# Chunk transitions of a delta-rule scan: head sums and lane spread on TensorE with constant selectors, and a reordered first stretch

## Chip, cores and metric

One Trainium2 chip, all 8 NeuronCores, one launch. The time is that of the slowest core, in microseconds (us). Each core computes the scan of its batch element itself; only the last blocks share rows among the four cores of a batch.

## What is computed

Input: `hidden` (2, 1024, 128) and weights. Output: four residual blocks, each behind a layer norm: block A (a gated recurrence), a feed-forward block with attention and four experts, block B (a Fourier-domain mixer), the feed-forward block again. The change is in block A alone:

```
q, k, v = silu(depthwise conv of 4 taps of hidden @ W_ctrl), 16 heads of 8; q, k normalised
per token and head:  pred  = S^T k
                     S     = alpha * S + beta * k (v - pred)^T        (S is 8 x 8)
                     read  = S^T q
vec = u * rotate(vec @ W_block) + (1 - u) * cand                      (a linear recurrence)
out = (concat(rmsnorm(read), rmsnorm(vec)) @ W_out + b) * sigmoid(gate)
```

## The kernel before

**Tiling.** The 1024 tokens are 8 segments of 128, each of 8 chunks of 16 tokens (64 chunks). A lane (partition) in the prepared data is a segment and a head. Within a chunk the recurrence is solved in closed form from decayed products of pairs of tokens (`LA` between keys, `PA` between query and key); between chunks a state of 8 x 8 per head is carried by one 8 x 8 transition (the "map") and one added term per chunk.

**First stretch, to about 83 us.** `convolved` (L683) makes keys, then queries, then values. VectorE multiplies pairs of keys (`pair_products`, L553, three groups of pairs), TensorE sums them over a head's channels (`head_sums`, L669), VectorE decays them into `LA` (`decayed_pairs`, L1198), multiplies the keys into `ZK` (L1212, in PSUM) and solves 15 steps of two instructions (L1218, L1219). POOL makes the query products (L1507 on), then `VX` (L1513) and `QD` (L1516). TensorE turns weights, values and keys (`turned`, L698; `WX`, `VX`, `KX`), ScalarE copies them to token order (`to_tokens`, L929; `keys_to_tokens`, L935). `w_consts` (L1555 to L1561) and three scales (L1195) are constants of later parts, put here on VectorE behind the key products.

**The maps.** `maps_of_segment` (L768) fills a bank with 32 matmuls: for one segment 8 chunks, twice (transition and added term), with rows of four heads by 8. Only one of the four heads in a row block is meant, so they are masked with `head_in_four` (ScalarE, `masked_maps`, L1010; VectorE for segment 0, L1250) and summed over the four (VectorE, `maps_summed`, L1252). VectorE then spreads the sum by `lane_in_head` (`maps_spread`, L1261), and one matmul with `same_head` (`steps_of_segment`, L781) brings row i of each head's map to all 8 lanes of the head.

**The loop.** One order written out by hand, 100 iterations on VectorE (L1355): iteration n has chunk step n (`step`, L1279: multiply L1286, reduce L1289; needs the steps bank of its segment), at c == 1 and 2 of a segment the sums and the spread of the next, at c == 2 the turn of the last segment's states (L1273), tree inputs of the `vec` recurrence up to n == 18, and from `READS_FROM` on one of 64 read pieces (`read_piece`, L1316: products L1326 and L1329 with rates `RB`, reductions L1333 and L1336). ScalarE runs a matching order (from L1089): states masked by head (L1025), placed (L1035), next maps masked at c == 6, reads moved (L1042), keys masked per chunk (L1007), operands staged (L1053 to L1055). TensorE's is L821 on: steps, next maps, reads of the segment two back (L795, L799). Every engine runs its instructions in order, waiting at semaphores. POOL solves the pair rates in the meantime (`solve_rates`, L1417, once `PA` and `LA` are whole), SP stores them and loads them back spread over lanes (`rates_in`, L641; later ones on ScalarE's queue), then POOL folds and unfolds the tree of `vec`. Behind the loop come norms (L842), rates, vector products (L874) and the projection, and at about 192 us the next block.

```
            for g in range(1, SEG + 1):
                if g < SEG:
                    steps_of_segment(g)
                if g + 1 < SEG:
                    maps_of_segment(g + 1)
```

## Time and profile before

| | us |
|---|---|
| median of 3 runs (463.58 to 465.7) | 463.96 |
| the profiled execution | 466.08 |
| its span, slowest core (core 1; others 455.8 to 460.8) | 464.0 |
| busy in the span: TensorE / VectorE / ScalarE / POOL | 348.3 / 315.5 / 265.8 / 209.1 |
| first chunk step (VectorE) | 83.42 |
| last read piece ends | 184.47 |

All times in the text are from the start of the span of core 1. PE is TensorE's matmul side, PEld its weight loads, DVE VectorE, ACT ScalarE, POOL GpSimd, SP the sync engine. A clock of 1.00 is 2.4 GHz, 0.50 is 1.2 GHz; values between are a mean of the two over a stretch. An fp32 matmul is recorded as two instructions, so "x8" for plain matmuls is four of the program's.

### The profile page before, as it was taken

What the parts mean: (1) busy time and instruction counts of PE and PEld (TensorE: products, weight loads), DVE (VectorE), ACT (ScalarE), POOL (GpSimd) and SP (SyncE); (2) the same over time, 40 slices, a digit from 0 to 9 for tenths busy, and PEclk for the clock granted to TensorE, in tenths of its full rate; (3) what the DMA queues carried; (4) which work ended last, traced back from release to release, by engine and by line L of the source; (5) the groups of instructions that cost most, each with busy time, mean ns of one, the idle gap of its engine ahead of it and who ended that gap; (6) DMA issues with size and microseconds to landing.
All of it is one profiled execution on the core that took longest, in us unless ns stands there. A gap on an engine that the chain in (4) does not pass through costs nothing.

```text
span 464.0 us, 6905 instructions; the slowest of 8 cores (455.8 to 464.0 us)
## 1 busy us (share of the span) xinstructions
PE 348.3 (75%) x2404; PEld 201.2 (43%) x2404; DVE 315.5 (68%) x749; ACT 265.8 (57%) x525; POOL 209.1 (45%) x284
## 2 busy tenths in 40 slices
PE   4989766744766689743869999799997777648676
PEld 1434345422633689521212222256655464624355
DVE  6668994999788979787264874557237867524644
ACT  1397618633765445374859999765444306358551
POOL 9357970799997893302854444400000220225400
PEclk9999865956866556795679999999999889559969
DMA  7011126400534574014743000000000000581000
GB/s 178 21 47 47 47 45 118 144 2 0 183 91 93 148 197 109 0 57 139 226 130 86 2 1 1 1 0 1 0 2 0 1 0 1 170 195 34 1 2 11
DMA packets 26976, 29.36 MB, mean 63 GB/s; under 512 B 3133, under 2 KB 23229, under 8 KB 26814
## 3 DMA queue, kind: packets, MB, share of 16 engines
q1 hardware_dynamic: 24780, 21.62, 17.5%
q10 hardware_dynamic: 2162, 7.31, 6.5%
q8 instruction: 19, 0.31, 0.3%
q14 instruction: 15, 0.12, 0.1%
HBM read 18.92 MB, written 7.34 MB: 57 GB/s over the span
## 4 chain that ended last, share of the span: by engine, by line
PE 35%; DVE 22%; ACT 19%; issue 8%; DMA 6%; POOL 6%; SPq 3%; ACTq 0%; POOLq 0%; DVEq 0%
ACT PX L2309 7%; PE PS L2154 5%; POOL PAIR L563 4%; PE PS L2147 4%; PE PS L694 3%; PE PS L2173 3%; PE PS L2135 3%; DMA qs_d<-QP 3%; ACT LQK L1035 2%; PE PS L2107 2%; DVE VW L1286 2%; PE PS L2045 2%; DVE VW L1289 2%; SPq L2006 2%; PE PS L1603 1%
## 5 line engine op out<-in xcount | busy, mean ns | idle before, releaser
L2309 ACT ACTIVATE PX<-PS 128x1024 f32<-128x1024 f32 (+3 forms) x112 | 85.8, 923 | 18.8 <-PE PS L2107 18.7
L2028 POOL TENSOR_TENSOR PX<-PX,maskf 128x256 f32<-128x256 f32 (+1 forms) x48 | 43.3, 925 | 40.7 <-ACT PX L2309 40.6
L2135 PE MATMUL PS<-PX,VA 128*32 128x512 f32 (+9 forms) x640 | 55.6, 440 | 3.7 <-POOL PX L2028 3.7
L2107 PE MATMUL PS<-QS,KS 64*128 64x512 bf16 (+9 forms) x320 | 38.5, 315 | 19.0 <-DMA QS<-MT 12.9
L2107 PEld LDWEIGHTS PS<-QS,KS 64*128 64x128 bf16 x320 | 12.2, 97 | 62.8 <-ACT PX L2309 32.5
L2473 DVE RECIPROCAL DEN<-DEN 128x512 f32<-128x512 f32 (+1 forms) x12 | 33.8, 2820 | 0.4
L784 PE MATMUL PS<-PRD,same_head 128*128 128x512 f32 x16 | 13.3, 929 | 26.5 <-DVE PRD L1265 26.5
L2472 DVE LOAD_MASK_SELECT DEN<-PS x12 | 0.2, 14 | 46.6 <-PE PS L2135 46.4
L1797 POOL TENSOR_TENSOR TKV<-QKF,VF 128x260 f32<-128x260 f32 x1 | 1.2, 1207 | 66.1 <-DVE QKF L1740 66.1
L1035 ACT ACTIVATE LQK<-PRD 32x256 f32<-32x256 f32 x32 | 13.3, 414 | 28.3 <-DVE PRD L1273 28.0
L2147 PE MATMUL PS<-HT,fw 128*128 128x512 f32 (+1 forms) x54 | 23.5, 580 | 2.2 <-ACT HT L511 1.8
L2028 POOL TENSOR_TENSOR PX<-PX,mask_own 128x128 f32<-128x128 f32 x32 | 14.5, 468 | 20.2 <-ACT PX L2309 19.5
L2135 PEld LDWEIGHTS PS<-PX,VA 128*32 128x32 f32 x640 | 14.2, 112 | 20.8 <-POOL PX L2028 10.3
L1422 POOL TENSOR_TENSOR XL<-PA,LA 128x120 f32<-128x120 f32 (+7 forms) x15 | 15.7, 1044 | 14.0 <-DVE PA L1203 12.9
L694 PE MATMUL PS<-HT,CWT 128*128 128x512 f32 (+3 forms) x48 | 21.9, 611 | 0.0
L2020 POOL TENSOR_TENSOR VA<-QKV,rrms 128x256 f32<-128x256 f32 x8 | 5.7, 745 | 35.9 <-DVE rrms L2410 35.9
L563 POOL TENSOR_TENSOR PAIR<-CY 128x1024 f32<-128x1024 f32 (+15 forms) x16 | 20.5, 1315 | 3.2 <-ACT CY L926 3.2
L799 PEld LDWEIGHTS PS<-QW,LQK 128*128 128x128 f32 x128 | 21.8, 256 | 0.0
L2525 DVE SCALAR_TENSOR_TENSOR X<-PS,wts,X 128x96 f32<-128x96 f32 x32 | 9.5, 316 | 17.9 <-PE PS L2173 17.3
L799 PE MATMUL PS<-QW,LQK 128*128 128x32 f32 x128 | 21.2, 319 | 0.0
L1423 POOL TENSOR_TENSOR PA<-PA,XL 128x120 f32<-128x120 f32 (+7 forms) x15 | 15.5, 1034 | 1.2
L2147 PEld LDWEIGHTS PS<-HT,fw 128*128 128x128 f32 x54 | 11.2, 219 | 11.0 <-issue 5.7
(367 smaller groups left out, 919.9 us busy)
## 6 DMA issues: line engine op xcount, KB each, us to landing
RB<-rates_d ACTq DMA_DIRECT2D x13, 512.0 KB, 5.7
KS<-ks_d SPq DMA_DIRECT2D x8, 256.0 KB
RB<-rates_d SPq DMA_DIRECT2D x3, 512.0 KB, 8.3
ks_d<-QP SPq DMA_DIRECT2D x4, 384.0 KB, 2.7
QS<-qs_d SPq DMA_DIRECT2D x10, 126.0 KB
LQK<-CY SPq DMA_DIRECT2D x16, 64.0 KB, 2.6
rates_d<-PA SPq DMA_DIRECT2D x1, 1024.0 KB, 4.0
ks_d<-QP SPq DMA_DIRECT2D x4, 256.0 KB, 2.7
```

Of the source, the lines that this page charges most:

```text
L563: last = eng.tensor_tensor(to[:, :, first[s]:first[s] + C - later], side[:, :, later:C], bcast(keys[:, :, s], 2, C - later), ALU.mult)
L694: last = pe.matmul(PS[:, k, skip:CH], CWT[:, 4 * n + j, :], HT[:, t + skip - back_by:t + CH - back_by], start=(j == 3), stop=True, skip_gr ...
L799: last = pe.matmul(to, SB[:, 1 - g % 2, HALF * u + i], QW[:, :, tokens(g * NC + HALF * u + i)], start=False, stop=True, skip_group_check=True)
L1035: last = act.activation(SB[at, 1 - g % 2, :, at], TURNED[at].rearrange("p (c x) -> p c x", c=NC), ACT.Copy)
L1422: link(eng.tensor_tensor(pv, bcast(PA[:, :, r:C, r], 3, r), bcast(LA[:, :, r, 0:r], 2, n), ALU.mult))
L2028: pool.tensor_tensor(block, block, bcast(L.mask[:], 1, 2 * halves), ALU.mult).then_inc(L.probs_masked, 1)
L2107: last = pe.matmul(PS[:, 2 * (u % DEPTH) + side, at:at + w - c0], KS[rows, pair, kt * P:(kt + 1) * P], QS[rows, pair, qc * w + c0:(qc + 1) ...
L2135: last = pe.matmul(PS[32 * h:32 * h + 32, SCORES_BANKS + it % 2, c0:w], VA[g][:, kt, h, :], px[:, i % 2, at:at + w - c0], start=(kt == 0), ...
L2147: last = pe.matmul(PS[:, bank + m, 0:w], fw[:, col + m * P:col + (m + 1) * P], HT[:, c * CH:c * CH + w], start=True, stop=True)
L2154: last = pe.matmul(PS[:, bank + m, 0:w], fmid[:, first + k, m * P:(m + 1) * P], h, start=(k == 0), stop=(k == len(parts) - 1))
L2309: act.activation(tile(PX[u % PDEPTH][:]), tile(PS[:, k:k + 2, :]), ACT.Exp).then_inc(L.probs_ready, 1)
L2473: link(v.reciprocal(DEN[:, 0:w], DEN[:, 0:w]))
```

## The change

TensorE sums the masked heads: `head_rows` holds four 128 x 128 selectors (the identity, rows kept where the head is h of four), made once by ScalarE, and four accumulating matmuls of 128 columns put the sum into the map bank itself. ScalarE (VectorE for segment 0) only copies the unmasked maps to SBUF before (`move_maps`) and the two halves of the sum after (`move_sums`). The spread over the lanes is in eight selectors `lane_rows` (`same_head` with the rows of lane i), made once by ScalarE, and `steps_of_segment` becomes eight matmuls of 64 columns. VectorE has neither sums nor spread in the loop, and reads start at iteration 32, so the loop has 96.

In the first stretch banks and some SBUF places are given out anew; the keys are multiplied before the decays; `KX` is copied half by ScalarE, half by VectorE; all own decays (`PA`) are made before the key masks; the masks of both halves go before the `KT` copies; `w_consts` and the scales go behind them; on ScalarE the scaling of `fw` goes behind the weights' turn; POOL makes `VX` before its third product group; the squared sums are made ahead of the own sums, in a bank of their own.

```diff
-        READS_FROM = 36
+        READS_FROM = 32
         PIECES = 4 * HALVES_N
         VEC_PIECE = 52
         MASKS_AT = 6
 
-        PAIR_BANK, SS_BANK, MEAN_BANK = 5, 4, 4
-        WEIGHT_TURN, VALUE_TURN, KEY_TURN = (4, 6), (2, 2), (2, 5)
-        MAP_BANK, STEP_BANK, READ_BANK, STAGE_BANK = (0, 1), (2, 3), (4, 5), (6, 7)
-        SPREAD_BANK, NORM_BANK, RES_BANK = (4, 4, 2), (2, 2, 4), 0
+        KEY_SUMS, OWN_SUMS, SS_BANK, SSQ_BANK, MEAN_BANK = (5, 6, 7), (4, 5, 6), 4, 3, 4
+        WEIGHT_TURN, VALUE_TURN, KEY_TURN = (4, 6), (2, 6), (2, 0)
+        MAP_BANK, STEP_BANK, READ_BANK, STAGE_BANK = (6, 7), (2, 3), (4, 5), (0, 1)
+        SPREAD_BANK, NORM_BANK, RES_BANK = (4, 4, 2), (2, 2, 4), 6
         RATES_PIECE, NORM_PIECE = 49, 56
...
             turned(WX, 1, WEIGHT_TURN[1])
-            pe.wait_ge(tokens_ready, 2)
+            banks.all_read()
+            pe.wait_ge(squared, 3)
+            for g in range(SEG):
+                last = pe.matmul(PS[:, SSQ_BANK, g * H:(g + 1) * H], CSQ[:, g * ST:(g + 1) * ST], pick[:, H:2 * H],
+                                 start=True, stop=True)
+            last.then_inc(pair_full, 1)
+            pe.wait_ge(tokens_ready, 1)
             pair_group_summed(0, True)
             pair_group_summed(1, True)
-            pe.wait_ge(squared, 3)
-            for g in range(SEG):
-                last = pe.matmul(PS[:, SS_BANK, g * H:(g + 1) * H], CSQ[:, g * ST:(g + 1) * ST], pick[:, H:2 * H],
-                                 start=True, stop=True)
-            last.then_inc(pair_full, 1)
-            banks.all_read()
             pe.wait_ge(pool_scaled, POOL_VX)
+            pe.wait_ge(tokens_ready, 3)
             turned(VX, 0, VALUE_TURN[0])
-            pe.wait_ge(tokens_ready, 4)
             turned(VX, 1, VALUE_TURN[1])
             pe.wait_ge(tokens_ready, 5)
-            pe.wait_ge(kx_ready, 1)
+            pair_group_summed(2, True)
+            pe.wait_ge(kx_ready, 2)
             turned(KX, 0, KEY_TURN[0])
-            pe.wait_ge(kx_ready, 2)
-            pe.wait_ge(pa_copied, PAIR_GROUPS[1][-1] + 1)
             turned(KX, 1, KEY_TURN[1])
...
+            def sums_of_segment(g):
+                pe.wait_ge(maps_moved, g + 1)
+                for h in range(ROWS // HD):
+                    last = pe.matmul(PS[:, MAP_BANK[g % 2], 0:2 * NC * HD], head_rows[:, h], MAPS[:, :, h],
+                                     start=(h == 0), stop=(h == ROWS // HD - 1))
+                last.then_inc(maps_summed, 1)
             def steps_of_segment(g):
 
                 pe.wait_ge(maps_ready, g + 1)
-                pe.matmul(PS[:, STEP_BANK[g % 2], :], same_head[:], LANE_MAPS.rearrange("p i c -> p (i c)"),
-                          start=True, stop=True).then_inc(steps_full, 1)
+                for i in range(HD):
+                    last = pe.matmul(PS[:, STEP_BANK[g % 2], i * NC * HD:(i + 1) * NC * HD], lane_rows[:, i],
+                                     SUMS[:, g % 2], start=True, stop=True)
+                last.then_inc(steps_full, 1)
...
-            pe.wait_ge(kt_ready, 3)
+            pe.wait_ge(kt_ready, 2)
+            pe.wait_ge(pa_copied, C)
             maps_of_segment(0)
-            pair_group_summed(2, True)
+            sums_of_segment(0)
             maps_of_segment(1)
             steps_of_segment(0)
-            pe.wait_ge(pa_copied, C)
+            sums_of_segment(1)
             for g in range(NCH):
...
                 if g > 1:
                     reads_of_segment(g - 2)
+                if g + 1 < SEG:
+                    sums_of_segment(g + 1)
             reads_of_segment(SEG - 1)
...
-            act.wait_ge(w_loaded, W_LOADED)
-            act.activation(fw[:, 0:3 * D], fw[:, 0:3 * D], ACT.Copy, scale=fn[:, 0:1])
-            act.activation(fw[:, 3 * D:], fw[:, 3 * D:], ACT.Copy, scale=fn[:, 1:2]).then_inc(fw_ready, 1)
             convolved(2)
             to_tokens(1, WT, 0, WEIGHT_TURN[0])
             to_tokens(2, WT, 1, WEIGHT_TURN[1])
             act.wait_ge(pair_full, SSQ_FULL)
-            act.activation(SSQ[:].rearrange("p g h -> p (g h)"), PS[:, SS_BANK, 0:SEG * H], ACT.Copy,
+            act.activation(SSQ[:].rearrange("p g h -> p (g h)"), PS[:, SSQ_BANK, 0:SEG * H], ACT.Copy,
                            scale=HD * A_EPS).then_inc(tokens_ready, 1)
+            act.wait_ge(w_loaded, W_LOADED)
+            act.activation(fw[:, 0:3 * D], fw[:, 0:3 * D], ACT.Copy, scale=fn[:, 0:1])
+            act.activation(fw[:, 3 * D:], fw[:, 3 * D:], ACT.Copy, scale=fn[:, 1:2]).then_inc(fw_ready, 1)
+            act.wait_ge(lanes_loaded[2], 16 * SEG)
+            for h in range(ROWS // HD):
+                act.activation(head_rows[:, h], ident[:], ACT.Copy, scale=head_in_four[:, h:h + 1])
             to_tokens(3, VT, 0, VALUE_TURN[0])
             to_tokens(4, VT, 1, VALUE_TURN[1])
-            for u in range(2):
-                act.wait_ge(keys_stage, KEYS_SOLVED)
-                act.activation(KX[:, :, u * HALF:(u + 1) * HALF, 0:C],
-                               ZK[:, u * ST // 2:(u + 1) * ST // 2].rearrange("p (c s) d -> p d c s", s=C),
-                               ACT.Copy).then_inc(kx_ready, 1)
+            for i in range(HD):
+                act.activation(lane_rows[:, i], same_head[:], ACT.Copy, scale=lane_in_head[:, i:i + 1])
+            act.wait_ge(keys_stage, KEYS_SOLVED)
+            act.activation(KX[:, :, 0:HALF, 0:C], ZK[:, 0:ST // 2].rearrange("p (c s) d -> p d c s", s=C),
+                           ACT.Copy).then_inc(kx_ready, 1)
+            first_keys(0)
+            first_keys(1)
             keys_to_tokens(0)
             keys_to_tokens(1)
...
-            def masked_maps(g):
-                act.wait_ge(maps_ready, g)
+            def move_maps(g):
+                act.wait_ge(maps_summed, g)
                 act.wait_ge(maps_full, g + 1)
-                src = PS[:, MAP_BANK[g % 2], :].rearrange("p (n h x) -> p n h x", n=2 * NC, x=HD)
-                for h in range(ROWS // HD):
-                    last = act.activation(MASKED[:, :, h], src[:, :, h], ACT.Copy, scale=head_in_four[:, h:h + 1])
-                last.then_inc(maps_masked, 1)
+                act.activation(MAPS.rearrange("p n h x -> p (n h x)"), PS[:, MAP_BANK[g % 2], :], ACT.Copy
+                               ).then_inc(maps_moved, 1)
+            def move_sums(g):
+                act.wait_ge(maps_summed, g + 1)
+                if g > 1:
+                    act.wait_ge(state_made, NC * (g - 1) + 1)
+                    act.wait_ge(steps_full, g - 1)
+                act.activation(SUMS[:, g % 2], PS[:, MAP_BANK[g % 2], 0:NC * HD], ACT.Copy)
+                act.activation(STEPS[:, g % 2, :, :, HD],
+                               PS[:, MAP_BANK[g % 2], NC * HD:2 * NC * HD].rearrange("p (c x) -> p c x", x=HD),
+                               ACT.Copy).then_inc(maps_ready, 1)
...
                 if c == 0 and 1 <= g <= SEG:
                     states_by_head(g - 1)
+                    if g + 1 < SEG:
+                        move_sums(g + 1)
...
                 if c == MASKS_AT and g + 2 < SEG:
-                    masked_maps(g + 2)
+                    move_maps(g + 2)
...
             pair_products(v, 2, False, kk_prod)
-            w_consts(v, link)
-            v.wait_ge(a_late, LATE_LOADED)
-            for i in range(3):
-                v.tensor_scalar(awout[:, i], awout[:, i], asm[:, S_RMS + i:S_RMS + i + 1], None,
-                                ALU.mult).then_inc(wout_ready, 1)
+            v.wait_ge(pool_scaled, POOL_RATED)
+            v.wait_ge(lanes_loaded[1], 16 * SEG)
+            v.wait_ge(kk_prod, len(PAIR_GROUPS))
+            link(v.tensor_tensor(ZK.rearrange("p (c s) d -> p c s d", s=C), KD.rearrange("p d (c s) -> p c s d", s=C),
+                                 bcast(GAM[:, :, C, 1:C + 1], 3, HD), ALU.mult))
...
-                if s == 6:
-                    v.wait_ge(pair_full, OWN_FULL[0])
-                    decayed_pairs(0, True, PA, pa_copied)
-            v.wait_ge(pair_full, OWN_FULL[1])
-            decayed_pairs(1, True, PA, pa_copied)
+            v.wait_ge(keys_stage, KEYS_SOLVED)
+            v.tensor_copy(KX[:, :, HALF:NC, 0:C], ZK[:, ST // 2:ST].rearrange("p (c s) d -> p d c s", s=C)
+                          ).then_inc(kx_ready, 1)
+            for i in range(len(PAIR_GROUPS)):
+                v.wait_ge(pair_full, OWN_FULL[i])
+                decayed_pairs(i, True, PA, pa_copied)
...
+            w_consts(v, link)
+            v.wait_ge(a_late, LATE_LOADED)
+            for i in range(3):
+                v.tensor_scalar(awout[:, i], awout[:, i], asm[:, S_RMS + i:S_RMS + i + 1], None,
+                                ALU.mult).then_inc(wout_ready, 1)
+            v.wait_ge(tokens_ready, 6)
...
-            def first_masked():
-                g = 0
-                v.wait_ge(maps_full, g + 1)
-                src = PS[:, MAP_BANK[g % 2], :].rearrange("p (n h x) -> p n h x", n=2 * NC, x=HD)
-                link(v.tensor_tensor(MASKED, src, bcast(bcast(head_in_four[:], 1, 2 * NC), 3, HD), ALU.mult))
-            def maps_summed(g):
-                if g:
-                    v.wait_ge(maps_masked, g)
-                to = PS[:, STEP_BANK[g % 2], 0:NC * HD].rearrange("p (c x) -> p c x", c=NC)
-                by_head = MASKED.rearrange("p n h x -> p n x h")
-                link.open(v.tensor_reduce(to, by_head[:, 0:NC], AX.X, ALU.add))
-                link(v.tensor_reduce(STEPS[:, g % 2, :, :, HD], by_head[:, NC:2 * NC], AX.X, ALU.add))
-            def maps_spread(g):
-                if g:
-                    v.wait_ge(steps_full, g)
-                v.tensor_tensor(LANE_MAPS, bcast(PS[:, STEP_BANK[g % 2], 0:NC * HD], 1, HD),
-                                bcast(lane_in_head[:], 2, NC * HD), ALU.mult).then_inc(maps_ready, 1)
+            def first_moved():
+                v.wait_ge(maps_full, 1)
+                v.tensor_copy(MAPS.rearrange("p n h x -> p (n h x)"), PS[:, MAP_BANK[0], :]).then_inc(maps_moved, 1)
+                v.wait_ge(maps_summed, 1)
+                v.tensor_copy(SUMS[:, 0], PS[:, MAP_BANK[0], 0:NC * HD])
+                v.tensor_copy(STEPS[:, 0, :, :, HD],
+                              PS[:, MAP_BANK[0], NC * HD:2 * NC * HD].rearrange("p (c x) -> p c x", x=HD)
+                              ).then_inc(maps_ready, 1)
...
-            first_masked()
-            maps_summed(0)
-            maps_spread(0)
-            v.wait_ge(pair_full, OWN_FULL[2])
-            decayed_pairs(2, True, PA, pa_copied)
+            first_moved()
             for n in range(READS_FROM + PIECES):
                 g, c = divmod(n, NC)
                 if n < CHUNKS - 1:
                     step(n)
-                if g + 1 < SEG:
-                    if c == 1:
-                        maps_summed(g + 1)
-                    if c == 2:
-                        maps_spread(g + 1)
                 if n == 7:
...
-            for i in range(1, len(PAIR_GROUPS)):
-                pool.wait_ge(pair_full, 2 + i)
-                pair_products(pool, i, True, qk_prod)
+            pool.wait_ge(pair_full, 3)
+            pair_products(pool, 1, True, qk_prod)
             pool.wait_ge(lanes_scaled, LANES_RK)
             pool.wait_ge(lanes_loaded[2], 16 * SEG)
             pool.tensor_tensor(VX[:, :, :, 0:C], VD[:].rearrange("p d (c s) -> p d c s", s=C),
                                bcast(RK[:].rearrange("p (c s) -> p c s", s=C), 1, HD), ALU.mult).then_inc(pool_scaled, 1)
+            pool.wait_ge(pair_full, 4)
+            pair_products(pool, 2, True, qk_prod)
```

## Rows read from the trace of the kernel before

**Rows 1.** Stretches of the loop; columns: busy time of each engine, clock, DMA.

```profile
core 1: us, PE busy (x) PEld busy (x) DVE busy (x) ACT busy (x) POOL busy (x), PEclk, DMA share, GB/s
...
117.10:123.62 6.52, 5.50 (x58) 4.39 (x58) 5.59 (x20) 4.71 (x16) 6.52 (x2) 0.90 0.47 179
...
134.92:144.79 9.87, 6.40 (x54) 4.31 (x54) 8.84 (x29) 5.37 (x22) 9.01 (x16) 0.65 0.45 107
144.79:154.64 9.85, 5.72 (x20) 4.17 (x20) 8.82 (x29) 4.04 (x16) 6.38 (x34) 0.55 0.40 94
154.64:161.64 7.00, 3.33 (x16) 3.23 (x17) 6.08 (x21) 3.61 (x15) 6.00 (x22) 0.50 0.51 118
161.64:184.47 22.83, 20.28 (x128) 19.59 (x127) 19.46 (x44) 11.12 (x44) 15.86 (x14) 0.53 0.65 165
sum 101.05, PE 67.15 PEld 52.51 DVE 88.37 ACT 53.77 POOL 86.08; mean PE 7.46 PEld 5.83 DVE 9.82 ACT 5.97 POOL 9.56
```

**Rows 2.** Waits from 83.4 us on: total, times, longest.

```profile
ACT LQK L1035 <- DVE PRD L1273: 28.0, 8, 7.2
...
PE PS L784 <- DVE PRD L1265: 26.5, 6, 9.0
...
DVE PRA L1326 <- ACT PRB L1055: 5.2, 5, 1.6
```

**Rows 3.** VectorE's groups in the loop: busy, mean ns, idle before.

```profile
L1265 DVE TENSOR_TENSOR PRD<-PS,lane_in_head 128x512 f32<-128x512 f32 x7 | 4.8, 680 | 0.0
...
L1258 DVE TENSOR_REDUCE PS<-VW 128x64 f32<-128x256 f32 x7 | 4.2, 604 | 1.8 <-ACT VW L1016 1.8
L1259 DVE TENSOR_REDUCE VW<-VW 128x64 f32<-128x256 f32 x7 | 4.2, 600 | 0.0
```

**Rows 4.** VectorE in order of time, first stretch: start, us, what, idle before.

```profile
37.36 0.70 DVE L1557 TENSOR_TENSOR fqk<-fqk 128x8 f32<-128x8 f32 x1
...
39.59 0.85 DVE L1203 TENSOR_TENSOR LA<-PS,GAM 128x120 f32<-128x120 f32 x3
41.72 2.05 DVE L1203 TENSOR_TENSOR LA<-PS,GAM 128x96 f32<-128x96 f32 x12 [1.28 <-PE PS L675]
43.68 3.17 DVE L1212 TENSOR_TENSOR PS<-LQK,GAM 128x1024 f32<-128x1024 f32 x1
...
69.25 0.23 DVE L1219 TENSOR_TENSOR PS<-PS,PRD 128x64 f32<-128x64 f32 x1
...
83.42 0.22 DVE L1286 TENSOR_TENSOR VW<-PS,VW 128x64 f32<-128x64 f32 x1
```

**Rows 5.** TensorE in order of time, first stretch.

```profile
72.72 3.65 PE L701 MATMUL PS<-ident,KX 128*128 128x128 f32 x16 [2.61 <-ACT KX L995]
77.54 1.08 PE L777 MATMUL PS<-KM,WT 128*32 128x128 f32 x16 [1.17 <-ACT KM L940]
```

**Rows 6.** TensorE in order of time, two rounds of the loop.

```profile
120.77 1.13 PE L784 MATMUL PS<-PRD,same_head 128*128 128x512 f32 x2 [0.68 <-DVE PRD L1265]
...
124.65 0.98 PE L799 MATMUL PS<-QW,LQK 128*128 128x32 f32 x8
...
148.06 2.07 PE L784 MATMUL PS<-PRD,same_head 128*128 128x512 f32 x2 [3.46 <-DVE PRD L1265]
151.00 0.76 PE L795 MATMUL PS<-back,VT 128*128 128x128 f32 x2 [0.87 <-ACT QW L1042]
...
153.69 1.75 PE L799 MATMUL PS<-QW,LQK 128*128 128x32 f32 x8
```

**Rows 7.** ScalarE's groups in the loop.

```profile
L1035 ACT ACTIVATE LQK<-PRD 32x256 f32<-32x256 f32 x28 | 11.6, 414 | 27.3 <-DVE PRD L1273 27.0
...
L1016 ACT ACTIVATE VW<-PS,head_in_four 128x128 f32<-128x128 f32 x25 | 7.1, 363 | 1.4 <-PE PS L777 1.4
```

**Rows 8.** POOL in order of time: first and last of the 30 of its solve.

```profile
83.37 0.40 POOL L1422 TENSOR_TENSOR XL<-PA,LA 128x120 f32<-128x120 f32 x1 [12.88 <-DVE PA L1203]
...
116.31 0.51 POOL L1423 TENSOR_TENSOR PA<-PA,XL 128x120 f32<-128x120 f32 x1
```

**Rows 9.** DMA issues of the loop: KB each, us to landing.

```profile
RB<-rates_d SPq DMA_DIRECT2D x3, 512.0 KB, 8.3
rates_d<-PA SPq DMA_DIRECT2D x1, 1024.0 KB, 4.0
```

33 lines of the change are left out of this document (17 added, 16 removed).

## The prediction

> **What bounds it now.** I read the stretch table first, then the waits, then the engines' order of time. From 83.4 us, the first chunk step, to 184.5 us, the end of the last read piece, VectorE is the engine that seldom rests: it works 8.84 of 9.87 us in the segment from 134.92 and 88.37 of the 101.05 us of the nine stretches [rows 1]. The waits of that stretch say the same from the other side: ScalarE waits 28.0 us for VectorE's transpose, TensorE 26.5 us for VectorE's spread of the maps; in return VectorE waits 5.2 us for ScalarE's staging [rows 2] and 1.8 us for its masked maps [rows 3]. The stretch is a list of 100 iterations on VectorE, so what leaves that list shortens it, until another engine's own list is longer. This is the place to look, more than the engines' shares over the span.
>
> Before it lies the first stretch, whose chain goes key solve, keys turned, maps of segment 0, first step at 83.42 us [rows 4, 5]. I sum against the profiled execution, 466.08 us with a span of 464.0; the median of the runs is 463.96 us, 2.1 us under it, so a time of mine is that execution's result less 2.1. A measurement of this kernel tells about 0.5% (2.3 us) from no change.
>
> **Part 1, the loop on VectorE.** In segments 1 to 7 the change takes away the two head sums (604 and 600 ns) and the spread (680 ns), seven of each [rows 3]. In the order of time instructions overlap a little, so one set takes about 1.74 us of VectorE's list: 7 x 1.74 = 12.2 us. The 1.8 us of waiting for masked maps goes too [rows 3], as no sum is left on VectorE to wait. Together 14.0 us. The reads begin at iteration 32 instead of 36: the same 64 pieces and 63 steps, in 96 iterations instead of 100, which is no work less: nothing, as long as states, staging and rates come in time for it.
>
> **Part 2, what TensorE gets for it.** Per segment one matmul of 512 columns with one selector becomes eight of 64 columns with eight selectors, and four of 128 columns are added. The old one takes 1.13 us at the 2.4 GHz clock and 2.07 at 1.2 [rows 6]. The price of a 64-column matmul with its own weights is not in the trace. From below: four of 32 columns take 0.98 us at the full clock and 1.75 at the half one [rows 6], 0.245 and 0.44 each. From above: 128 columns, a quarter of the 512, 0.28 and 0.52. I take the lower end, as 32 columns cost nearly as much as 128 already, which says that loading sets it: 2.0 us full, 3.5 half (upper ends 2.2 and 4.1). The four sums of 128 columns: 1.1 and 2.1 us.
>
> The Trainium skill (TensorE: Matmul & The Clock Gate, "LDWEIGHTS (loading the stationary operand)") says that a load's time goes with the number of stationary columns, 128 / 1.2 GHz = 107 ns, however few columns then stream; it speaks against this split, and by it, with the two passes that each fp32 matmul shows here, eight loads would be an estimated 1.7 us instead of my 2.0. The rows' near-equal price for 32 and 128 columns agrees.
>
> TensorE and ScalarE now form a ring that can't be shortened by waiting less: sums (1.1) - ScalarE's two small copies and hand-offs (0.5) - steps (2.0) - maps of the next segment (1.3 with the hand-off) - reads (2.4: two halves of 0.98 and what runs ahead of each) [rows 6] - next sums. That is 7.3 us a round at the full clock. At the half clock: 2.1 + 0.6 + 3.5 + 1.9 (two groups of 16, the first 1.08, overlapping) + 4.4 (from 151.00 to 155.44) = 12.5 us [rows 5, 6]. VectorE's own segment, with read pieces, is 9.87 - 1.74 = 8.1 us [rows 1], its 0.7 us wait for staging kept. So at the full clock VectorE stays the bound and at the half clock TensorE is.
>
> ScalarE: four masked copies a segment (363 ns busy each, 1.1 us together) [rows 7] become one 512-column copy and two small ones, about 1.0 us. Nothing either way.
>
> **Part 3, the short segment.** Segment 3 has steps alone: 8 x 0.52 plus the transpose, 4.6 us where 6.52 stood [rows 1]. It begins at 82.4 (part 4) + 33.7 (from 83.42 to 117.10) - 3 x 1.74 = 110.9. There the ring binds even at the full clock, and TensorE comes to it cold, from idling through the inputs of the tree. It starts its round at 105.2, 1.6 us into segment 2: steps at the half clock 3.5, maps 1.1, reads 2.5, sums 1.1, to 113.4. ScalarE waits for that, then copies 0.5, places the states 1.7 (four copies of 414 ns) [rows 7], moves reads 0.4, masks keys 1.7, stages 0.6: to 118.3. The steps of segment 4 are ready at 115.9, and VectorE could take the first piece at 115.6. So the first piece is 2.7 us late: +2.7 (0 if TensorE is warm and the order of ScalarE covered, 8 if the half clock holds, which is the first rival).
>
> **Part 4, the first stretch.** VectorE multiplies the keys (3.17 us, from 43.68) before the decays instead of behind; the constants that stood at 37.36 go behind the keys' turning. The decays still end at 43.8, as their second and third group wait for TensorE [rows 4]; the solve then starts there instead of at 46.9. It ran to 69.48 with 0.8 us of own decays inside; now 21.8 us, to 65.6: -3.9. ScalarE's eight lane selectors (at most 0.36 us each) stand just ahead of its key copy and end at 66.2; TensorE's third own sum ends at 67.0; the keys turn in 3.65 us from there instead of 72.72; both first masks go ahead of the KT copies; the maps start at 71.7 instead of 77.54 [rows 5]: -5.8 us. Then most is given back. VectorE has two KT copies (about 1.1 each), the constants and the three scales (37.36 to 39.59, 2.2) [rows 4] in front of the first move, so it moves the maps at 75.7 though they are full at 73.6. Then copy 0.7, sums 2.1 (TensorE has just idled), copies 0.4, maps of segment 1 (1.9, queued ahead), steps 2.0 to 3.5. First step at 82.4, with the clock rising in between as it did here about 81; 80.6 if full throughout, 85 if half throughout. Against 83.42: -1.0 (-2.8 to +1.6). The third decay group that stood between maps and first step is within that.
>
> **Moved queues.** POOL puts VX before the third product group; VX waits for the value loads (about 55.3), and the group ends about 65, covered by the value turns; the solve on POOL waits for the last own decay, at 69.8 instead of 83.3. It takes 33.4 us (83.37 to 116.82) [rows 8], so to 103.2; storing 4.0 and loading 8.3 us [rows 9] gives rates at 115.5, before the first piece at about 118.3. If that cover of 2.8 us is gone, each us late is a us lost. SP starts its QW loads 8 us earlier, on idle DMA. POOL's tree waits for VectorE's inputs, then ends near 169 instead of 178: no bound.
>
> **Part 5, the tail.** From the last step's stretch on (161.64) TensorE works 20.28 of 22.83 us at clock 0.53 beside VectorE's 19.46 [rows 1]. Both move with the state chain, so nothing is gained or lost: TensorE's end lies 21.8 us behind the start of that stretch, VectorE's about 22.8. What follows 192 us is unchanged.
>
> **Sum:** -1.0 (start) - 12.2 - 1.8 (VectorE's list and waits) + 2.7 (short segment) = -12.3 us: 466.1 - 12.3 - 2.1 = 451.7 us.
>
> **Rivals.** *The ring at the half clock (slower).* The trace grants 0.65 and 0.55 in the two segments from 134.92 on and 0.53 behind 161.64 [rows 1]. If the ring runs at 1.2 GHz throughout, each of segments 4 to 6 takes 12.5 us and segment 4 starts at 121 (117.1 plus 0.6 and 3.5): 121 + 3 x 12.5 + 7.0 (154.64 to 161.64, the segment without sums) = 165.5 against 161.64, 3.9 us late: 468 us. It decides from a mean round of 11.2 us. For it: the reads are loads with little streaming, and behind 161.64 TensorE was nearly always busy and stayed low. Against: with maps in the round, continuous work brought 0.90 in the stretch from 117.10 [rows 1], and the low segments had idle before the steps (TensorE's 26.5 us) [rows 2], which the denser ring takes away. 7%; no change, at a mean round near 11, 6%.
>
> The Trainium skill (TensorE: Matmul & The Clock Gate, "What's actually happening") says that the clock is low by default and activity releases it; by that rule a ring that saturates at 1.2 GHz lifts itself out, and the time would be the forecast's. The stretch with clock 0.90 agrees; the tail from 161.64 speaks against it.
>
> *The ring partly low.* Rounds of about 10 us, half of them at the low clock: three segments 2 us longer than forecast: 457.5 us; rates coming late on POOL give up to 3 us of the same sign, 455. For it: the alternating clock of these segments. 20%.
>
> *More is gained.* First step at 80.6 and staging covered: -2.8 - 14.0 + 0.5 = -16.3: 447.5 us. Needs a warm TensorE from 65 us on. 12%.
>
> *The freed time is only waited away.* That is the first rival's mean round of 11: the sums leave VectorE and come back as waits for steps.
>
> **Numbers.** Forecast 55% (449 to 454.5), partly low 20% (454.5 to 460), more 12%, same 6%, slower 7%. Range 446.5 to 460, leaving the two last and a little of the others out. Faster by over 0.5% 0.87, within 0.06, slower 0.07.
>
> **What would show it.** Right: first step between 81 and 84 us; maps of segment 0 near 72; no reduce of 256 elements on VectorE in the loop; a segment with pieces 8 to 8.5 us; eight 64-column matmuls in about 2 us at clock 1.0; POOL's solve starting near 70. Wrong: VectorE waiting for the steps (TensorE) at each segment's head, with rounds of 10 us or more; waits for rate loads at the first pieces; TensorE's tail growing past 22 us behind the last steps, as VectorE comes earlier to the roots and the squared sums of the vectors and waits there.

## The result, and the profile of the changed kernel

The changed kernel is slower: 468.94 us (median of 20 runs, 462.75 to 471.43) against 464.37 for the kernel before (20 runs on the same chip). The ratio is 1.0082, with a 95% interval from 1.0053 to 1.0111. Forecast were 451.7 us and a range of 446.5 to 460. The ratios leave out runs with a disturbed die and runs far above a kernel's fastest, so where cores at a low clock come and go, a ratio can be kinder than the medians, which count every run.

The profiled run took 471.43 us. The first view is the list of cores (span, mean granted clock of TensorE):

```profile
core 0: 453.7 us, clock 0.835
core 1: 469.6 us, clock 0.811
core 2: 459.4 us, clock 0.844
core 3: 466.5 us, clock 0.809
core 4: 465.0 us, clock 0.809
core 5: 453.7 us, clock 0.838
core 6: 467.2 us, clock 0.813
core 7: 457.0 us, clock 0.839
```

Read it before anything else. Cores of one program on like data lie 16 us apart: four near 467 us at clock 0.81, four between 454 and 459 at 0.84. The chip's time is that of its slowest core. Over the 20 runs, 160 core spans, the middle one is 458.7 us, and 31 are above 463. In 28 runs of the kernel before, taken beside the first four experiments, the middle one of 224 is 458.8, and 21 are above 463. So a typical core gained nothing, and the slowest of eight lost. The median over runs of the slowest span is 467.1 us against 462.9. In 17 of the 20 runs at least one core is above 463, now one and now another; the profiled run, with four, is the slowest of the twenty.

Where each core stands can be read from VectorE's order of time: when the first step of each segment starts. Segments 0 to 7, in us, with the end of the last read piece (read off for each core; not a view of the profile):

```
                 seg 0    1      2      3      4      5      6      7    end
before, core 1    83.4   94.1  108.2  117.1  123.6  134.2  144.1  153.9  184.5
changed, core 1   85.7   99.3  108.6  115.4  123.3  137.2  149.5  161.8  191.9
changed, core 0   84.1   97.5  106.9  113.6  121.8  132.7  140.8  148.9  179.0
changed, core 2   86.8   99.8  109.2  116.0  120.7  130.6  138.7  146.8  183.1
```

Cores 3, 4 and 6 look like core 1 (rounds, from one segment's start to the next, of 13.9, 12.3 and 12.3 us in segments 4 to 6). Core 5 has 13.9, 9.8 and 8.1, and cores 0, 2 and 7 have 8.1 in segments 5 and 6. The granted clock of each core says more: all but core 2 fell to 0.50 between 113 and 116 us. Cores 0 and 7 were back at 1.00 after 10 us and core 5 after 24, while cores 1, 3, 4 and 6 stayed at 0.50 for 75 us. Core 7 came back in a stretch in which TensorE never rested:

```profile
core 7: us, PE busy (x) PEld busy (x) DVE busy (x) ACT busy (x) POOL busy (x), PEclk, DMA share, GB/s
...
122.00:126.00 4.00, 4.00 (x38) 3.81 (x41) 1.04 (x5) 3.18 (x11) 3.84 (x3) 0.50 0.00 0
126.00:130.00 4.00, 4.00 (x44) 3.46 (x36) 2.65 (x9) 1.54 (x5) 3.92 (x3) 0.91 0.00 0
```

The stretch table of cores 1 and 2, cut at the same times:

```profile
core 1: us, PE busy (x) PEld busy (x) DVE busy (x) ACT busy (x) POOL busy (x), PEclk, DMA share, GB/s
85.70:99.30 13.60, 13.60 (x54) 9.47 (x57) 8.65 (x23) 4.47 (x9) 12.59 (x13) 0.55 0.02 5
...
115.40:123.30 7.90, 7.41 (x38) 7.00 (x41) 3.92 (x17) 5.76 (x19) 7.82 (x3) 0.50 0.09 22
123.30:137.20 13.90, 13.41 (x108) 12.25 (x108) 7.25 (x25) 6.69 (x26) 13.27 (x12) 0.50 0.14 39
137.20:149.50 12.30, 11.81 (x84) 10.92 (x76) 7.15 (x26) 4.84 (x19) 6.44 (x24) 0.50 0.31 86
149.50:161.80 12.30, 11.81 (x61) 11.32 (x53) 7.15 (x26) 5.85 (x23) 9.91 (x42) 0.50 0.33 91
```

```profile
core 2: us, PE busy (x) PEld busy (x) DVE busy (x) ACT busy (x) POOL busy (x), PEclk, DMA share, GB/s
...
115.40:123.30 7.90, 7.41 (x88) 6.94 (x87) 5.47 (x24) 7.52 (x26) 7.82 (x3) 1.00 0.22 60
123.30:137.20 13.90, 12.26 (x151) 11.31 (x150) 11.81 (x42) 10.63 (x41) 13.27 (x11) 1.00 0.39 113
```

On core 1 the roles of [rows 1] have changed places: TensorE works 11.81 of 12.30 us at 0.50, and VectorE only 7.15. In the same time core 2 has TensorE at 1.00 and VectorE at 11.81 of 13.90. The same ring of waits, at two clocks. TensorE's order of time on core 1 shows both ends of the fall:

```profile
109.42 2.00 PE L795 MATMUL PS<-PRD,lane_rows 128*128 128x64 f32 x16 [0.49 <-ACT VW L1046]
...
113.92 0.46 PE L807 MATMUL PS<-back,VT 128*128 128x128 f32 x2 [1.49 <-ACT QW L1073]
114.22 0.98 PE L811 MATMUL PS<-QW,LQK 128*128 128x32 f32 x8
...
115.51 1.76 PE L811 MATMUL PS<-QW,LQK 128*128 128x32 f32 x8
117.08 2.05 PE L787 MATMUL PS<-VW,head_rows 128*128 128x128 f32 x8
119.62 3.68 PE L795 MATMUL PS<-PRD,lane_rows 128*128 128x64 f32 x16 [0.49 <-ACT VW L1046]
```

The eight 64-column matmuls take 2.00 us at the full clock and 3.68 at the half one; the four sums 1.14 and 2.05 (full-clock value from the same lines of other rounds). Core 2 has this order with the same rests of 0.49 and 1.49 us, some 0.6 us later, and stays at 1.00 until 142 us, where the half clock of the tail begins on it (in the kernel before at 146).

The other loss lies in front. The same view of core 1, first stretch:

```profile
73.23 0.65 PE L779 MATMUL PS<-KM,VT 128*32 128x128 f32 x16
78.09 2.08 PE L787 MATMUL PS<-VW,head_rows 128*128 128x128 f32 x8 [4.21 <-DVE VW L1285]
...
81.96 3.68 PE L795 MATMUL PS<-PRD,lane_rows 128*128 128x64 f32 x16
...
87.38 2.07 PE L825 MATMUL PS<-abog,ones 1*128 1x512 f32 x2
...
96.54 2.63 PE L795 MATMUL PS<-PRD,lane_rows 128*128 128x64 f32 x16
99.09 0.65 PE L779 MATMUL PS<-KM,WT 128*32 128x128 f32 x16
```

The maps of segment 0 are done at 73.9. TensorE then waits 4.21 us for VectorE's move, which stands behind the constants (its three awout scales alone run from 75.28 to 77.43, 2.15 us; in the kernel before they took 0.67, from 39.00). When it comes back, all it does runs at the half clock, up to the steps of segment 1 at 96.5: those stand in its queue behind 9 us of gate and mean matmuls, and VectorE waits for them until 99.3, where it began segment 1 at 94.1 before.

One gain is larger than its term in the sum. VectorE makes the inputs of the tree in segments 0 to 2, and one of them reads, before (first line) and in the changed kernel (the two others), all on core 1:

```profile
105.82 0.84 DVE L1312 TENSOR_SCALAR TRA<-RB,asm 128x512 f32<-128x512 f32 x1
```

```profile
90.85 0.83 DVE L1336 TENSOR_SCALAR TRA<-RB,asm 128x512 f32<-128x512 f32 x1
...
106.91 0.48 DVE L1336 TENSOR_SCALAR TRA<-RB,asm 128x512 f32<-128x512 f32 x1
```

POOL solves the rates from 83.4 to 116.8 us before, and from 70.1 to 100.4 now. The instruction takes 0.83 or 0.84 us in that time and 0.48 behind it, and the ten inputs in segments 1 and 2 take 7.1 us together instead of 10.5. So these two segments last 16.1 us instead of 23.0, where sums and spread account for 3.5. The slow awout scales fall in the time of the solve too. That POOL's work is what slows VectorE is read from the times alone; no run here takes one without the other.

The waits of core 2 from 85 us on say what a core with fast rounds does with its time:

```profile
DVE vss L1397 <- PE PS L889: 7.0, 1, 7.0
...
PE PS L889 <- POOL XL L1550: 5.6, 1, 5.6
```

Behind the last step VectorE stands 7.0 us for the squared sums of the vectors, and these wait for POOL's tree, whose multiply L1550 ends at 172.3.

### The profile page after: what moved, and what is told of

The parts are those of the page before. It is cut to its first block, busy times and chain, and to the rows that moved or that the text cites. A ratio compares the mean times of both kernels' runs of the same rounds, so it can differ in the third digit from the quotient of the medians.

```text
span 469.6 us, 7241 instructions; the slowest of 8 cores (453.7 to 469.6 us)
## 1 busy us (share of the span) xinstructions
PE 375.6 (80%) x2580; PEld 236.4 (50%) x2580; DVE 299.2 (64%) x728; ACT 267.0 (57%) x529; POOL 204.5 (44%) x284
## 4 chain that ended last, share of the span: by engine, by line
PE 49%; DVE 16%; ACT 13%; issue 7%; DMA 6%; SPq 4%; POOL 4%; ACTq 0%; POOLq 0%; DVEq 0%
ACT PX L2325 6%; PE PS L2170 5%; PE PS L697 5%; PE PS L2163 4%; PE PS L795 4%; PE PS L811 3%; PE PS L2189 3%; PE PS L2151 3%; PE PS L787 2%; DMA qs_d<-QP 2%; PE PS L2123 2%; PE PS L779 2%; DMA X<-x 2%; POOL PAIR L566 2%; PE PS L889 1%
## 5 line engine op out<-in xcount | busy, mean ns | idle before, releaser
L795 PE MATMUL PS<-PRD,lane_rows 128*128 128x64 f32 x128 | 25.0, 377 | 2.9 <-ACT VW L1046 2.9
L795 PEld LDWEIGHTS PS<-PRD,lane_rows 128*128 128x128 f32 x128 | 24.0, 287 | 5.5 <-ACT VW L1046 4.5
L811 PEld LDWEIGHTS PS<-QW,LQK 128*128 128x128 f32 x128 | 26.7, 307 | 0.0
L811 PE MATMUL PS<-QW,LQK 128*128 128x32 f32 x128 | 25.7, 361 | 0.0
L1310 DVE TENSOR_TENSOR VW<-PS,VW 128x64 f32<-128x64 f32 x63 | 13.7, 218 | 10.6 <-PE PS L795 9.6
L566 POOL TENSOR_TENSOR PAIR<-CY 128x1024 f32<-128x1024 f32 (+15 forms) x16 | 18.9, 1224 | 3.1 <-ACT CY L941 3.1
L787 PE MATMUL PS<-VW,head_rows 128*128 128x128 f32 x64 | 14.6, 400 | 5.0 <-DVE VW L1285 4.2
L1350 DVE TENSOR_TENSOR PRA<-RB,PS 128x256 f32<-128x256 f32 x16 | 6.6, 414 | 17.8 <-ACT PRB L1086 17.5
```

The source lines that it names most:

```text
L566: last = eng.tensor_tensor(to[:, :, first[s]:first[s] + C - later], side[:, :, later:C], bcast(keys[:, :, s], 2, C - later), ALU.mult)
L787: last = pe.matmul(PS[:, MAP_BANK[g % 2], 0:2 * NC * HD], head_rows[:, h], MAPS[:, :, h], start=(h == 0), stop=(h == ROWS // HD - 1))
L795: last = pe.matmul(PS[:, STEP_BANK[g % 2], i * NC * HD:(i + 1) * NC * HD], lane_rows[:, i], SUMS[:, g % 2], start=True, stop=True)
L811: last = pe.matmul(to, SB[:, 1 - g % 2, HALF * u + i], QW[:, :, tokens(g * NC + HALF * u + i)], start=False, stop=True, skip_group_check=True)
```

## The experiments

Every kernel was timed beside the kernel before, on the same chip. The second column has the median, the number of runs and the longest of them. "Low" counts the cores of its one profiled run that needed at least 1 us more than the kernel's usual round in segment 5 or 6.

| kernel | median us (runs, longest) | ratio to before (95%) | first step | low |
|---|---|---|---|---|
| the change | 468.9 (20, 471.4) | 1.0082 (1.0053 to 1.0111) | 84.1 to 87.2 | 5 |
| e1 constants late | 462.0 (10, 467.8) | 0.9905 (0.9862 to 0.9947) | 78.6 to 81.0 | 5 |
| e2 steps twice | 466.1 (10, 499.6) | 1.0018 (0.9983 to 1.0053) | 85.4 to 90.8 | 0 |
| e3 filler | 464.3 (10, 478.3) | 0.9986 (0.9946 to 1.0027) | 84.5 to 87.9 | 0 |
| e4 stretch only | 460.5 (7, 475.7) | 0.9930 (0.9891 to 0.9970) | 80.3 to 83.3 | 0 |
| e5 late, filler | 455.3 (6, 457.7) | 0.9775 (0.9721 to 0.9829) | 77.9 to 82.0 | 0 |
| e6 stretch, late | 458.5 (7, 475.0) | 0.9867 (0.9820 to 0.9914) | 79.7 to 80.8 | 0 |
| e7 stretch, reads from 32 | 461.8 (12, 467.5) | 0.9946 (0.9909 to 0.9982) | 80.9 to 83.5 | 0 |
| e8 spread back | 459.4 (6, 464.9) | 0.9851 (0.9790 to 0.9912) | 83.1 to 85.7 | 0 |
| e9 warm gap | 464.2 (12, 478.2) | 0.9979 (0.9941 to 1.0018) | 80.6 to 83.6 | 3 |
| e10 late, spread back | 460.2 (13, 464.8) | 0.9895 (0.9854 to 0.9936) | 79.6 to 82.0 | 2, part |
| e11 filler once, late | 466.1 (14, 473.2) | 0.9902 (0.9847 to 0.9958) | 78.1 to 81.5 | 4 |
| e12 short tree | 456.2 (6, 467.9) | 0.9767 (0.9705 to 0.9830) | 79.0 to 81.6 | 0 |
| e13 sums between, late | 460.6 (13, 482.5) | 0.9877 (0.9834 to 0.9920) | 78.2 to 80.1 | 1 |
| e14 filler elsewhere, late | 455.0 (6, 462.6) | 0.9777 (0.9737 to 0.9818) | 78.7 to 82.1 | 2 |

**The first stretch.** e1 takes the constants out of the way:

```diff
-            w_consts(v, link)
-            v.wait_ge(a_late, LATE_LOADED)
-            for i in range(3):
-                v.tensor_scalar(awout[:, i], awout[:, i], asm[:, S_RMS + i:S_RMS + i + 1], None,
-                                ALU.mult).then_inc(wout_ready, 1)
...
             first_moved()
+            w_consts(v, link)
+            v.wait_ge(a_late, LATE_LOADED)
...
             for n in range(READS_FROM + PIECES):
```

> The changed kernel with the constants and the three scales moved on VectorE from in front of the first move of maps to behind first_moved(), where VectorE waits for the steps. Theory A (two causes: a late and cold start, and rounds of TensorE that run on each core either at the full clock, 8.1 us, or at the half clock, 12.3 us, the slowest core setting the time): the first move at 74 instead of 77.4, TensorE idle under 1.5 us before the sums instead of 4.2, the gate matmuls at clock 1.0, first step at 79 to 81 instead of 85.7, second segment begun near 90 instead of 99.3; every core 6 to 9 us shorter in its own mode of rounds, so 460 to 463 us if some core still has half-clock rounds, 452 to 455 if none has. Rival B (only the rounds cost, the start is covered by the tree inputs on VectorE): under 2 us of difference.

The first step came at 78.6 to 81.0 us and segment 1 began at 88.7 to 91.1 instead of 97.4 to 100.7. The time fell by 1.8%. Of 80 core spans the middle one is 449.9 us, 8.8 less than in the change, yet the slowest of a run's eight is 460.2: five cores still had slow rounds. Fast and slow cores are now plain side by side, with last read pieces at 173.2 and 185.4.

e9 leaves the constants and fills TensorE's wait instead:

```diff
             maps_of_segment(0)
+            for _ in range(3):
+                pe.matmul(PS[:, MAP_BANK[1], :], same_head[:], head_rows[:].rearrange("p h l -> p (h l)")[:, 0:512],
+                          start=True, stop=True)
             sums_of_segment(0)
```

> The changed kernel (constants where the change has them) with three extra matmuls of 512 columns behind the maps of segment 0, into the map bank of segment 1, which is written over before it is read, so the output is the same. They fill TensorE's wait of 4.2 us for VectorE's first move. Theory (the wait costs mostly by the clock that falls in it, not by its own length): sums 1.1 instead of 2.1, maps 1.1 instead of 1.9, steps 2.0 instead of 3.7 us, so the first step comes at 81.5 to 83.5 instead of 84 to 86, and segment 1 begins at 91.5 to 94 instead of 97.5 to 99.3 on core 1, as the gate's matmuls run at the full clock too. The rounds behind are not changed by it: some cores at 12.3 us. Time 462 to 466 us against 468.9. Rival (the clock falls anyway, for lack of work between the hand-offs behind the move): sums or steps at the half clock, first step at 84 or later, segment 1 at 96 or later, 467 to 470.

```profile
78.72 1.16 PE L787 MATMUL PS<-VW,head_rows 128*128 128x128 f32 x8 [2.53 <-DVE VW L1288]
...
80.82 2.00 PE L795 MATMUL PS<-PRD,lane_rows 128*128 128x64 f32 x16
...
83.69 1.12 PE L828 MATMUL PS<-abog,ones 1*128 1x512 f32 x2
```

That is TensorE's order of time on core 1. The wait is as late as before, but nearly all behind it runs at the full clock (0.50 only from 87.4 to 90.8): first step 82.9, segment 1 at 92.8 instead of 99.3. So 6.5 us at the start of segment 1 is the clock that fell in the wait; the lateness of the move itself is the smaller part (e1's core 1 begins segment 1 at 89.5, 3.3 earlier again). The time, 464.2, is what the theory gave.

**The loop.** e2 doubles the step matmuls (the same result written twice):

```diff
-                for i in range(HD):
+                for i in list(range(HD)) * 2:
```

> The changed kernel with the eight step matmuls of each segment issued twice. Theory A (TensorE's ring is the bound on the slow cores): half-clock rounds grow from 12.3 to 16.0 us and full-clock rounds from 8.1 to about 9.3, so cores with half-clock rounds lose about 18 to 22 us and the chip is at 485 to 495 us. Rival (VectorE and ScalarE bound the loop and TensorE's length is only a symptom): the rounds stay within 1 us of 8.1 and 12.3 and the time within 5 us of 469.

The expectation missed the median by far. With 2 us more work in each round the kernel was no slower than the change (466.1 against 468.9; the intervals of the ratios just touch). But two of its ten runs took 499.3 and 499.6 us, over the 485 to 495 expected: in both, cores 2 and 3 needed 492 to 498 us at a clock of 0.77 or 0.78, and the six others 457 to 464 at 0.85 or more. The longest run of any other kernel here is 487.1, of the kernel before. No trace of such a run was kept, so that these two cores ran the ring at the half clock is not shown. The stretch table of core 1 in the profiled run, which took 467.0:

```profile
120.00:130.00 10.00, 9.51 (x130) 8.91 (x128) 5.45 (x25) 7.29 (x24) 9.84 (x4) 1.00 0.17 49
130.00:140.00 10.00, 9.51 (x111) 8.93 (x104) 7.14 (x26) 7.35 (x26) 9.69 (x7) 1.00 0.20 55
```

TensorE works 9.51 of 10.00 us, at 1.00, and all eight cores have the same rounds, 10.1, 8.6 and 8.6 us. So a long ring doesn't by itself mean a low clock; whether it is safe from one, the two long runs leave open. e3 tried that with less added work, two matmuls of 128 columns behind the sums, from segment 1 on:

```diff
                 last.then_inc(maps_summed, 1)
+                for i in range(2 if g else 0):
+                    pe.matmul(PS[:, MAP_BANK[(g - 1) % 2], i * P:(i + 1) * P], head_rows[:, 3], same_head[:],
+                              start=True, stop=True)
```

> The changed kernel with two more matmuls of 128 columns per segment, from segment 1 on, behind the sums, where TensorE waits 0.5 us for ScalarE; their output is overwritten. Theory A with the guess that more streamed columns in the pauses keep the clock up: fewer than four cores of eight with half-clock rounds, best case none and 453 to 458 us. If the pauses do not decide the clock: as many slow cores, rounds of 12.3 plus 0.5 us, 471 to 474 us.

All eight cores had rounds of 8.1 us in segments 5 and 6, the best case of the expectation, but the time is 6 us over what that case named. 464.3 is the change's time less its slow rounds, with the cold start still in it and, on some cores, POOL's tree behind.

e5 has both edits.

> The changed kernel with both edits: the constants and their three scales behind the first move (as in the kernel with late constants, 462.0 us), and two extra 128-column matmuls per segment behind the sums (as in the kernel with them alone, 464.3 us; their result lands in a map bank that is written over before it is read, so the output is the same). Theory (the two losses are separate, cold start 6 to 8 us by the constants, half-clock rounds 4.2 us each by the clock falling on some cores): they add. First step at 78.5 to 81 us on all cores, segment 1 begins at 88.5 to 91, all eight cores have rounds of 8.1 us, the last read piece ends at 172 to 178, and the chip takes 451 to 456 us. Rival A (where TensorE starts earlier, the clock falls at another place, as three cores of the kernel with late constants showed): one or more cores keep rounds of 12.3 us, 459 to 463 us. Rival B (POOL's tree of the last scan is what the fast cores then wait for, as a wait of 7.0 us for the squared sums on a core with fast rounds says): rounds are 8.1 everywhere, but VectorE waits 7 us or more behind the last step, the last read piece ends at 177 to 182, and the chip takes 456 to 459.

The two losses are separate and add up: 455.3 us, in the range, and 3.0% under the change by the ratios, where e1 gained 1.8% and e3 1.0%. The rounds of segments 5 and 6 are 8.1 us on every core, segment 7 starts at 137.1 to 144.2, and the last read piece ends at 170.6 to 174.2, where the prediction's sum put it at 172.2 (184.5 less 12.3). That agreement is in part luck: on core 4 the first step came at 79.8, 2.6 us ahead of the forecast, and VectorE then stood 4.3 us for the squared sums behind the last step. (The profiled run, from which these times are, is the fastest of the six, 449.9 us.) Of 48 core spans the middle one is 447.5, 11.5 less than in the 17 runs of the kernel before beside them. On core 4 one sees the fillers (L791) act at the place where other kernels' cores stay low:

```profile
108.07 2.05 PE L787 MATMUL PS<-VW,head_rows 128*128 128x128 f32 x8
109.92 1.00 PE L791 MATMUL PS<-same_head,head_rows 128*128 128x128 f32 x4
110.75 1.90 PE L798 MATMUL PS<-PRD,lane_rows 128*128 128x64 f32 x16
112.58 0.64 PE L779 MATMUL PS<-KM,WT 128*32 128x128 f32 x16
```

The sums run at the half clock, the fillers bridge to the steps, and the maps behind are at the full clock again (0.64, not 1.08). So the clock does fall here, on all eight cores; what the added work changes is how long it stays down. The time at 0.50 between the starts of segments 3 and 7, in us, for cores 0 to 7 (read off the granted clock of each core; not a view of the profile):

```
core                0    1    2    3    4    5    6    7
the change         18   46    4   47   47   26   46   18
e1 late            40   16   24   45   45   46   16    5
e2 steps twice      0    0    0    0    0    0    0    0
e3 filler           1    1    1    4   13   10    1   10
e5 late, filler    15    8    8   15    4   11   13    7
```

e11 gives the fillers to segment 3 alone (`range(2 if g == 3 else 0)`).

> Late constants, and the two extra 128-column matmuls behind the sums of segment 3 alone (with them in seven segments 455.3 us, with none 462.0). In the kernel with none, core 4's clock fell to 0.50 at 107.9 us, in the sums of segment 3, and TensorE then rested 0.49 us before each of the steps and stayed there; with the fillers core 4 fell at the same place and was back at 1.00 in the next steps, 110.8 us. Theory (what counts is that TensorE comes out of the half clock once, in the short segment; at the full clock the ring holds itself): rounds of 8.1 us on all or seven of eight cores, 454.5 to 457 us. Rival (every round needs its own fillers): cores fall in segments 4 to 6 and rounds of 12.3 us show on two or more of them, 459 to 463.

The rival was right: cores 0, 1, 3 and 6 fell and had rounds of 13.9 and 12.3 us. The median, 466.1, lies even above its range. Once is not enough.

Two last kernels ask what the fillers do. e13 adds no work but takes away the rest ahead of the steps:

```diff
                 if g > 1:
-                    reads_of_segment(g - 2)
+                    reads_of_segment(g - 2, (0,))
                 if g + 1 < SEG:
                     sums_of_segment(g + 1)
+                if g > 1:
+                    reads_of_segment(g - 2, (1,))
```

> Late constants, and TensorE's sums of a segment stand between the two halves of its reads instead of behind them; no work is added. So the second half (1.3 us at the full clock, 2.3 at the half) covers ScalarE's two small copies, for which TensorE rests 0.49 us ahead of the steps in every round at the half clock. Theory (a rest ahead of the steps is what keeps the clock low; fillers there helped because they fill it): the rests are gone, at most one core keeps low rounds, rounds are 8.1 us, 454 to 458 us, with no useless work. Rival (the clock asks for more work, not for fewer rests): cores with low rounds remain, now of 11.8 us instead of 12.3, as the hand-off leaves the ring, 459.5 to 461.5 us against 462.0. Second rival (the maps' move is not there yet in the middle of the reads): a new wait of TensorE at the sums, rounds as before, 462 or more.

```profile
core 5: us, PE busy (x) PEld busy (x) DVE busy (x) ACT busy (x) POOL busy (x), PEclk, DMA share, GB/s
...
105.50:114.90 9.40, 9.40 (x48) 9.28 (x51) 3.96 (x18) 6.22 (x21) 9.24 (x4) 0.50 0.65 169
114.90:126.70 11.80, 11.80 (x88) 11.17 (x92) 7.26 (x26) 6.33 (x23) 11.25 (x10) 0.50 0.16 47
126.70:138.10 11.40, 11.40 (x80) 10.81 (x76) 7.17 (x27) 4.85 (x19) 7.12 (x25) 0.50 0.33 93
138.10:149.50 11.40, 11.40 (x77) 10.94 (x67) 7.17 (x26) 5.85 (x23) 8.62 (x39) 0.50 0.35 102
```

Seven cores of the profiled run have 8.1 us, and one low core is what the theory allowed; but that core, 5, ran 44 us without a single rest, at 0.50. So no rest is needed to keep the clock low, and the theory for this run falls. Whether rests make it likelier, one core of one run can't say. The time (460.6) is the rival's.

e14 adds the work of e5 where it fills no rest, ahead of the maps:

```diff
                 if g + 1 < SEG:
+                    for i in range(2):
+                        pe.matmul(PS[:, MAP_BANK[(g + 1) % 2], i * P:(i + 1) * P], head_rows[:, 3], same_head[:],
+                                  start=True, stop=True)
                     maps_of_segment(g + 1)
```

> Late constants, and the same two extra 128-column matmuls for segments 2 to 7, but ahead of the maps, where TensorE is busy on both sides, instead of behind the sums (455.3 us there; they write into the map bank that the maps then fill, so the output is the same). Same amount of work, and the rest ahead of the steps is not filled. Theory (the place counts): cores with low rounds remain, and these are now 12.3 plus 0.5 to 1.0 us, the two fillers at the half clock: 462 to 467 us. Rival (the amount counts): all eight cores at 8.1 us, 454 to 457.

```profile
core 1: us, PE busy (x) PEld busy (x) DVE busy (x) ACT busy (x) POOL busy (x), PEclk, DMA share, GB/s
...
117.10:132.00 14.90, 14.41 (x100) 13.14 (x104) 7.31 (x26) 6.69 (x26) 13.96 (x17) 0.50 0.13 37
132.00:145.20 13.20, 12.71 (x88) 11.72 (x84) 7.15 (x26) 4.83 (x19) 9.09 (x47) 0.50 0.28 80
```

Mixed. In the profiled run cores 1 and 3 are low, with rounds of 14.8 and 13.3 us, as the theory of the place has it, and two of its six runs took 462 us. The four others took 452.2 to 455.7, about as the rival of the amount has it. The added work helps where it fills no rest too, as the median is e5's; that it helps more surely behind the sums rests on two long runs of six against none of six.

**One part at a time.** e4 keeps the reordered stretch and puts the old loop back (sums, spread and masks as before, one matmul of 512 columns, reads from 36).

> The reordered first stretch alone: the changed kernel with the sums and the spread back on VectorE and the masks on ScalarE, one step matmul of 512 columns, and reads from iteration 36 as before. Theory A: the maps of segment 0 at 73 instead of 77.5 us, the constants still in front, first masks at 77.4, first step near 80.9 instead of 83.4, then the old loop of 101 us on every core: 461 to 463 us, faster than before by 2 to 3. Rival C (the reordering itself makes the start later, by the gaps it opens on TensorE): first step at 84 or later and 465 us or more.

It came out a little under the expected range, 460.5: first step 80.3 to 83.3, rounds of 9.9. e7 is e4 with `READS_FROM = 32`.

> The reordered stretch alone with the reads from iteration 32 instead of 36, which is the one part of the change that is in none of the other kernels by itself. The prediction's step (96 iterations hold the same work as 100): within 1.5 us of the 460.5 us of the same kernel with the reads from 36, segment 4's head 1 to 3 us later through the first pieces and the last read piece at the same time. Rival A (pieces come before POOL's rates or ScalarE's staging are there): a wait of 2 us or more at the first piece, 462.5 to 466. Rival B (the last steps' stretch gets shorter but TensorE's list behind it does not, so that VectorE waits there for the squared sums): rounds the same and a wait of 3 us or more behind the last step, 462 to 464.

461.8: the first read segment takes 11.6 us instead of 10.6 to 11.1, and the last piece ends at 180.4 to 183.3 instead of 179.0 to 182.4. The step of the prediction that gave this nothing holds within what can be told. e6 is e4 with the constants behind the spread of segment 0.

> The reordered stretch alone (sums and spread on VectorE, as before; 460.5 us), with the constants and scales moved behind the first segment's masking, sums and spread. Theory (2.2 us of constants stand between full maps and their use, and in this kernel nothing of TensorE's comes behind them but one matmul): the first step comes 2 to 3 us earlier than in the kernel with the stretch alone, at 77.5 to 80.5 us, rounds stay 9.9 us, and the chip takes 457.5 to 459 us. Rival (the first read pieces wait for POOL's rates or ScalarE's states, so an earlier first step is waited away): first step 2 to 3 us earlier, but the last read piece less than 1 us, 460 to 461.

458.5, as expected. The first step is at 79.7 to 80.8, in the mean of the cores 2.1 us earlier, and the last piece ends 1.9 us earlier; the intervals of the two ratios overlap. In this kernel the lateness of the constants costs its own length and no more.

e8 keeps the sums on TensorE and gives the spread back to VectorE:

```diff
-                for i in range(HD):
-                    last = pe.matmul(PS[:, STEP_BANK[g % 2], i * NC * HD:(i + 1) * NC * HD], lane_rows[:, i],
-                                     SUMS[:, g % 2], start=True, stop=True)
-                last.then_inc(steps_full, 1)
+                pe.matmul(PS[:, STEP_BANK[g % 2], :], same_head[:], LANE_MAPS.rearrange("p i c -> p (i c)"),
+                          start=True, stop=True).then_inc(steps_full, 1)
```

> The changed kernel with only the head sums on TensorE: the spread over the lanes is back on VectorE (680 ns and a small copy of a quarter us per segment), and one matmul of 512 columns makes the steps instead of eight of 64. Constants stay where the change has them. VectorE's round is 8.1 + 0.9 = 9.0 us; TensorE's ring at the half clock is 12.3 less 1.6 (3.68 becomes 2.07) plus 0.3 for the hand-off through VectorE, 11.0 us. Theory (each core falls to the half clock or not, and then the ring decides): cores at 9.0 and cores at 11.0, the slowest of them with the start of the change (first step near 85, segment 1 near 96 to 98): 464 to 466 us. Rival (the clock falls because eight loads in a row are little streaming, and one matmul of 512 columns keeps it up): all eight cores at 9.0 us, 461 to 463. Second rival (the sums on TensorE are the costly half, whatever the steps look like): as slow as the change, 468 to 470.

All eight cores have rounds of 8.8 us, as the first rival had it, in spite of the change's start (first step 83.1 to 85.7), and the time is below its range, 459.4 us. But its reason does not hold: the clock did fall. On core 0 it was 0.50 for all of segment 2 (106.2 to 115.0, TensorE working 7.89 of 8.80 us) and 0.62 in segment 5, and every core spent 11 or 12 us at 0.50 between the starts of segments 3 and 7. By the ratios it beats the change by 2.3% with half of it. Two of its six runs took 464.3 and 464.9 us, with two or three cores at 458 to 463 and a clock of 0.82 or 0.83. TensorE rests more in it than in the change: on core 4 it works 8.14 of the 10.40 us of segment 4. e10 is e8 with late constants:

> Only the head sums on TensorE (the spread back on VectorE, one 512-column matmul for the steps; with the constants of the change 459.4 us), with the constants and scales behind the first move, sums and spread. Theory (start and loop are separate losses): first step at 78 to 81 instead of 83 to 86, segment 1 at 88 to 91 instead of 93.5 to 96, rounds 8.8 on all eight cores, 452.5 to 455.5 us. Rival (POOL's tree is the bound of the tail, and it starts with VectorE's inputs, a few us earlier, but lasts as long): VectorE waits for the squared sums 3 us or more, 456 to 458.

The start came 3 to 4 us earlier, as expected (segment 1 at 89.9 to 92.3), but the chip's time did not, 460.2, and the ratios of e8 and e10 overlap. Cores 1 and 5 had a low stretch (10.0 and 11.8 us in segments 3 and 4, 10.2 in segment 6) that no core of e8's profiled run shows. The expectation missed.

**POOL's tree.** e12 is e5 without the sum of the two products in the first level of the tree, so the last scan's values are not the reference's:

```diff
-            link(eng.tensor_tensor(to, to, tt, ALU.add))
+            if l > 1:
+                link(eng.tensor_tensor(to, to, tt, ALU.add))
```

> Late constants and fillers in seven segments (455.3 us), and the sum of the two products in the first level of POOL's tree left out (one instruction of 3.45 us, so the values of the last scan are not the reference's). On the core shown of the kernel without that cut, POOL's chain from the last tree input (104.5 us) to its last sum (161.8) is in the chain that ends last, and VectorE then waits 4.3 us for the squared sums. Theory (the prediction's no bound for POOL was wrong; it is the bound of the tail where the rounds are short): that wait falls to 1.5 us or less, the last read piece ends 2.5 to 3.5 us earlier, 451.5 to 453.5 us. Rival (TensorE's list of weight loads behind the last steps, at the half clock there, is as long as POOL's): the wait goes from POOL's sum to a TensorE line of its own, less than 1 us gained, 454.5 to 456.

The same wait, in e5 (core 4, first) and here (core 0, second):

```profile
DVE vss L1400 <- PE PS L892: 4.3, 1, 4.3
```

```profile
DVE vss L1400 <- PE PS L892: 1.4, 1, 1.4
```

The wait shrinks by 2.9 us and core 4's last read piece ends at 169.6 instead of 172.5, as the theory has it. Only four of e5's cores had such a wait (4.2 to 4.5 us); the four others had 1.4 already. The chip's time does not follow: 456.2, ratio 0.9767 against e5's 0.9775. Its slowest core, 1, is one with the later rounds; from its last read piece at 172.7 it needs 280.0 us to the end of its span, where core 4 needs 272.4. This part of the program is the same in all kernels, and it varies by core by as much as the wait is worth. So both are right in part.

## Why the prediction was wrong

Core 1 of the changed kernel can be laid against the forecast. The steps of segment 4 were to be ready at 115.9 us; it began at 123.3: 7.4 late. From there to the start of segment 7 it took 38.5 us, where the forecast leaves 25.7 (segment 7 at 153.9 less 12.3, that is 141.6): 12.8 late. From there to the last read piece it took 30.1, against 30.6 before. Together 19.7 us behind the forecast end of 172.2, 7.4 behind the kernel before.

- **What bounds it, part 1 (VectorE's list): right.** No reduce of 256 elements is left, a round on a core at the full clock is 8.1 us as forecast, and e5 ends its last read piece at 170.6 to 174.2, though with an early start and a late tree that offset each other.
- **Part 2, prices: right.** Steps 2.00 and 3.68 us (2.0 and 3.5), sums 1.14 and 2.05 (1.1 and 2.1), ring at the half clock 12.3 (12.5). The Trainium skill (TensorE: Matmul & The Clock Gate, "LDWEIGHTS (loading the stationary operand)") led to an estimate of 1.7 us for the eight; measured are 2.00, so the rows' lower end was the better price.
- **Part 2, the clock: the step that failed.** "The ring at the half clock" had 7 in 100, as one state of the program. It is the state of a core: seven of eight fell around the head of segment 3, four of them stayed at the half clock through all rounds and into the tail, and the fifth through one round and a part of the next. My mean round of 11.2, from which the change loses, has to be formed on the slowest core, and there it is 12.8 (38.5 / 3). That rival said 468 us, and 468.9 was measured. The nearness is in part luck: the rival had the loop end 3.9 us late from an early start; on core 1 the last read piece was 7.4 late from a late one, and the unchanged part behind it gave 1.8 back. The argument against it was that continuous work lifts the clock, from 0.90 in a stretch of [rows 1]. It did so on cores 0, 5 and 7 and not on the four others. The tail spoke against it, and I weighed that too little.
- **The rule of the Trainium skill.** Core 1 works 13.41 of 13.90 us at 0.50, and e13's core 5 rests not at all in 44 us at 0.50. The Trainium skill (TensorE: Matmul & The Clock Gate, "What's actually happening") says that activity releases the clock. By that rule these rings had to lift themselves. Those of cores 0, 5 and 7 did, after 10 to 24 us. Those of four cores here and of e13's core 5 did not, and the measurement decides: a busy ring may stay at the half clock.
- **Part 4, the first stretch: -1.0 forecast, +2.3 at the first step, and 5.2 at segment 1.** The maps stood at 72.8 (forecast 71.7). The move came at 77.4 instead of 75.7, and of these 1.7 us 1.5 are the three scales among the constants, which took 0.67 us where they stood before and take 2.15 now. From the move to the first step it took 8.3 us instead of 6.7: I priced the sums at the half clock, but let the clock rise behind. It did not, for 18 us, as e9 shows by its contrast (6.5 us at segment 1). I stopped at the first step and never carried the cold engine on to the gate's matmuls, which stand ahead of the steps of segment 1 in TensorE's queue.
- **Part 3, the short segment: right at the full clock.** Core 2 takes 4.8 and 9.8 us for segments 3 and 4, 1.9 more than 4.6 and 8.1; forecast were 2.7. It is the only core that stayed at the full clock there: cores 0 and 7, low for 10 us, take 8.2 or 8.1 and 10.9.
- **The loop's list in segments 1 and 2: a gain left out.** They take 6.9 us less, of which the sum had 3.5. The rest came with POOL's earlier solve, whose time VectorE's tree inputs no longer share. Without it the change would have lost more.
- **POOL's solve and rates: right.** The solve starts at 70.1 (69.8), and on no core does VectorE wait more than 1.3 us for a load of the rates.
- **POOL's tree, "no bound": wrong on cores with fast rounds.** It starts behind VectorE's last tree input, in iteration 18, which the late segment 1 holds back, and core 2 waits 7.0 us for what comes from it. It costs the chip little so long as slower cores set the time.
- **Part 5, the tail: right** in its own terms, 30.1 us against 30.6.

The profiled spans differ by 5.6 us (469.6 and 464.0). Segment 1 is late by 5.2 us; by segment 4 that is regained (123.3 against 123.6), as segments 1 and 2 last 16.1 us instead of 23.0, and segment 3 gives 1.4 of it back. The three rounds lose 8.2 (38.5 against 30.3) and the tail gains 0.5: the last read piece is 7.4 us late. The unchanged part behind it gives 1.8 back (277.7 us instead of 279.5).

Two sums of the prediction are slightly off and change nothing: its terms give 457.7 and 447.7 us for the partly low ring and for the larger gain, not 457.5 and 447.5, and a first step at 84, not 85, with the half clock throughout.

What stays open: why seven cores fall around the head of segment 3 and core 2, with the same rests and the same order, does not, and why three of the seven come back while four stay for 75 us. Added work shortens the fall (e5) or prevents it (e2's profiled run), and neither the rest alone (e13) nor the place alone (e14) accounts for it.

## What to carry to other kernels

Where a chain moves from VectorE to TensorE, price the ring at both clocks, and if at the half clock it is longer than the list it replaces, count on the slowest of eight cores to run it there, since a busy TensorE need not climb out. Look at each core's own rounds and at the longest runs, not at the median alone, before explaining a mean, and follow a cold engine through everything in its queue, not only to the next hand-off. Independent work on TensorE can be worth more than its own time: two matmuls too many in each round and constants in another place made of this change, 0.8% slower, a kernel 2.3% faster than the one before (six runs, the longest 457.7 us). An engine's price can hang on what another does at the time: the same VectorE instruction took 0.84 us in the time of POOL's solve and 0.48 behind it.

## What the runs showed that I had not expected

More work did not make the median worse: with the eight step matmuls doubled, it was 466.1 us against 468.9, and in the profiled run all eight cores had rounds of 8.6 us, where without them four were at clock 0.50 with 12.3. Two of its ten runs took 499 us all the same. And TensorE without any rest from 105.5 to 149.5 us stayed at 0.50 on one core, while the seven others ran the same list in rounds of 8.1 us.
